# A decoder block on eight cores: maxima laid out block-diagonally, one 512-column shift per bank, and the second stage's instruction order changed

## The chip, the cores and the metric

One Trainium2 chip, all 8 cores. Each core computes 16 of the 128 batch elements. The metric is the device time of the slowest core in microseconds, median over runs.

## What is computed

A decoder layer with norms after each part, on `x` of shape (128, 128, 256) and a context of the same shape, in f32:

```python
x = layernorm(x + self_attention(x))       # 16 heads of 16, bias by relative position, softmax
x = layernorm(x + cross_attention(x, ctx)) # 16 heads of 16, softmax
x = layernorm(x + ffn(x))                  # gate and up 256 -> 704, silu, down 704 -> 256
```

The context of self-attention is reshaped from head-major order, so a row of it mixes batch elements of all 16 tiles of a core. In the feed-forward part, activations and weights are quantised to FP4 in blocks of 16 and dequantised ahead of each product.

## The kernel before

The instructions of each engine are written out by hand, in order, with semaphores between engines. Each engine works its own list through from the top; a wait holds up all that stands behind it. Products that need more than f16 are made of a high and a low half of each operand (`PARTS`, three products).

**First stage** (`for i in range(TILES + 1)` on each engine): self-attention for 16 tiles of one batch element (128 tokens). `scores` are four PSUM banks, bank g holding heads of row group g, four heads of 128 columns in each; `bank[0]` to `bank[3]` are the other four. A tile goes:

- ScalarE writes the relative bias into a pair of banks (`bias`, L607), TensorE adds q times k in one pass (`first_scores(pair)`, L310), DVE takes the maximum of each row and head (`maxima`, L959) into `mx`, one column per head.
- TensorE turns `mx` (`turn`, L343) into `bank[1]`, ScalarE copies it into `mt` (`copy_shift`, L589), heads on partitions and tokens on columns.
- ScalarE writes the bias again, transposed (`seed`, L607), TensorE computes the exact transposed scores (`products`, L320), and subtracts the maxima with matmuls of `negsel` (minus one in one row per head) and `mt` (`shifted`, L327), one of 128 columns for each head.
- ScalarE takes the exponential (L582), TensorE multiplies by v (`attend`, L337), ScalarE copies (`ct`), TensorE turns it back, DVE divides by the denominators (`ctx`).

ScalarE's order in a tile is: seed 0, `ct`, `copy_shift`, seed 1, queries and keys of the next tile, exponentials 0 with the next bias 0 behind them, exponentials 1, the high half of a later x (L597), next bias 1. Between them it prepares weights.

**Second stage** (`for r in range(STEPS)`, 20 steps): a pipeline over tiles. In step r, tile r is at output projection and norm 1 (`o`), tile r-1 at cross-attention scores (`sc`), r-2 at context, output projection and norm 2 (`cx`), r-3 at gate and up (`ga`), r-4 at down and norm 3 (`dn`). TensorE's order in a full step: turn of `x1` (waits for the exponentials, whose bank it takes), `attend` 0, turn of `att`, `attend` 1, query projection, turn of `xq`, turn of `ct`, output projection 1, gate and up of half 0, remainder of the queries (L519), turn of `ctx`, gate and up of half 1, output projection 2 (`wo_n`, L291), `first_scores(0)`, turns of `hq` (L349), `first_scores(1)`, `down(0)`, `down(1)` (L467), turn of the maxima, `products`, `down(2)`, `shifted`. Gate and up write into the same four banks as the scores, so `first_scores(p)` waits for DVE's `h0` or `h1`, the end of `times_up(p)` (L1119), which reads them.

In the same step DVE does `ctx`, the residual of norm 1, `times_gate` (L1113, waits for ScalarE's tanh L697) and `times_up` for both halves, residual and statistics of norm 2 (L1048, L1052, L1056), the maxima, then the norm (L1060) and the rounding to FP4 of `x2` (`xs_c`, `xn_c`, `xm_c`, `xq`) interleaved with that of `h` (`hs`, `tg`, `hm`). ScalarE takes the high half of `xq` (L727), GpSimd the low half (L888). GpSimd also computes `rstd` for each norm, the low half of `x1` (L882), and part of the rounding of `h` (L857, L859, L866).

SP's queue loads `x_o` and `att` two steps ahead and stores y once ScalarE's `output` (L707) has made it; in each step the store stands behind the loads.

In the last steps, where no attention work is left, `stay_warm` gives TensorE matmuls whose result nobody reads (L377).

## Time and profile before

| | |
|---|---|
| median of 3 runs | 512.82 us (512.80 to 514.27) |
| the profiled execution | 512.68 us; span of its slowest core 511.1 us |
| spans of the 8 cores | 506.4 to 511.1 us |
| busy share | TensorE 82%, DVE 76%, ScalarE 65%, GpSimd 38% |
| chain that ended last | PE 38%, DVE 19%, issue 18%, ACT 18% |
| DMA | 19.03 MB, 37 GB/s on average |

The span is from the first to the last instruction of a core. The first stage runs to about 170 us, the second from there to the end. "Idle before" is time in which an engine did nothing before an instruction, with what released it. The granted clock is that of TensorE, as a share of 2.4 GHz. In a timeline, instructions that follow each other can overlap by some tenths of a microsecond, since the start of one does not wait for the last write of another.

### The profile page before, as it was taken

The page shows a single profiled execution, that of the slowest core. Times are in us where ns is not written, and L with a number is a line of the kernel's source. Part 1 is how long each engine was busy: PE and PEld are TensorE (multiplying, and loading weights), DVE is VectorE, ACT ScalarE, POOL GpSimd, SP SyncE. Part 2 cuts the span into 40 slices and gives each one's busy share as a digit, 9 for nine tenths or more (in the row PEclk, how much of TensorE's full clock was granted, in tenths as well). Part 3 has the DMA queues.
Part 4 walks back from the last instruction along what each step waited for, and adds up shares of the span by engine and source line. Part 5 has one row for each costly group of instructions (what it writes and reads, how often), then busy time and mean ns, then how long its engine had stood idle before and what let it go on. Part 6 is the DMA issues. An engine that isn't in the chain of part 4 may idle for free.

```text
span 511.1 us, 17831 instructions; the slowest of 8 cores (506.4 to 511.1 us)
## 1 busy us (share of the span) xinstructions
PE 418.6 (82%) x6116; PEld 318.5 (62%) x6116; DVE 388.6 (76%) x987; ACT 332.9 (65%) x627; POOL 193.8 (38%) x319
## 2 busy tenths in 40 slices
PE   2697888888888978787898888888888898787873
PEld 2486766767666866565676666666666666564542
DVE  3877887878765233759889988999899899887880
ACT  2388888889898666436567666766576666654232
POOL 2113123132101242113466436644654564455421
PEclk9999999999999999889999999999999999998995
DMA  8911111111070210000010011011101100000000
GB/s 227 316 61 23 13 12 24 13 20 17 12 187 12 26 40 24 22 22 3 24 32 24 11 35 33 2 33 34 32 3 34 32 13 1 13 12 5 8 12 21
DMA packets 42327, 19.03 MB, mean 37 GB/s; under 512 B 34048, under 2 KB 40192, under 8 KB 42112
## 3 DMA queue, kind: packets, MB, share of 16 engines
q1 hardware_dynamic: 42240, 17.90, 14.0%
q8 instruction: 51, 0.84, 0.7%
q14 instruction: 36, 0.29, 0.2%
HBM read 13.70 MB, written 4.19 MB: 35 GB/s over the span
## 4 chain that ended last, share of the span: by engine, by line
PE 38%; DVE 19%; issue 18%; ACT 18%; POOL 3%; DMA 2%; ACTq 1%; DVEq 1%; SPq 0%; POOLq 0%
PE scores L297 11%; DVE mx L959 6%; ACT scores L607 6%; ACT e L582 5%; PE work L291 5%; PE work L343 4%; PE work L281 4%; PE scores L310 3%; PE work L349 2%; DMA small_sb<-small 2%; POOL xq L888 2%; ACT q L572 2%; PE scores L349 1%; PE work L467 1%; PE work L337 1%
## 5 line engine op out<-in xcount | busy, mean ns | idle before, releaser
L959 DVE TENSOR_REDUCE mx<-scores 128x8 f32<-128x1024 f32 x64 | 77.3, 1210 | 15.7 <-PE scores L310 15.7
L582 ACT ACTIVATE e<-scores 128x1024 f32<-128x1024 f32 x64 | 63.7, 1022 | 6.3 <-PE scores L327 6.2
L297 PE MATMUL scores<-wgu,xqt 128*128 128x352 f16 x384 | 64.0, 318 | 1.7 <-ACT xqt L740 1.7
L297 PEld LDWEIGHTS scores<-wgu,xqt 128*128 128x128 f16 x384 | 37.8, 99 | 21.7 <-issue 2.3
L572 ACT ACTIVATE q<-work,qk_scale 128x256 f16<-128x256 f32 x96 | 40.1, 471 | 10.5 <-PE work L519 9.7
L467 PE MATMUL work<-wdn,hqt 128*128 128x256 f16 x288 | 38.1, 282 | 9.4 <-ACT hqt L767 9.4
L827 POOL TENSOR_TENSOR wnorm<-wnorm,wmagic 128x384 f32<-128x384 f32 x12 | 12.0, 1000 | 78.1 <-DVE wnorm L1038 78.1
L337 PE MATMUL work<-e,v 128*32 128x128 f32 x1024 | 39.6, 282 | 2.0 <-ACT e L582 1.1
L767 ACT ACTIVATE hqt<-work 128x768 f16<-128x768 f16 x32 | 24.2, 807 | 22.6 <-PE work L349 22.6
L327 PE MATMUL scores<-mt,negsel 128*128 128x128 bf16 x512 | 38.2, 224 | 0.0
L467 PEld LDWEIGHTS work<-wdn,hqt 128*128 128x128 f16 x288 | 26.9, 100 | 16.5 <-issue 11.7
L607 ACT ACTIVATE scores<-bias_kq 128x1024 f32<-128x1024 f32 x32 | 32.8, 1023 | 6.1 <-DVE mx L959 6.1
L589 ACT ACTIVATE mt<-work 128x128 bf16<-128x128 f32 x32 | 8.9, 278 | 40.3 <-PE work L343 40.3
L607 ACT ACTIVATE scores<-bias_qk 128x1024 f32<-128x1024 f32 x32 | 32.8, 1024 | 3.3 <-DVE bias_kq L993 1.8
L327 PEld LDWEIGHTS scores<-mt,negsel 128*128 128x128 bf16 x512 | 30.9, 100 | 4.1 <-issue 0.4
L337 PEld LDWEIGHTS work<-e,v 128*32 128x32 f32 x1024 | 26.0, 111 | 10.0 <-issue 8.2
L888 POOL TENSOR_TENSOR xq<-xq 128x256 f16<-128x256 f32 x16 | 10.7, 670 | 52.9 <-ACT xq L727 52.9
L281 PE MATMUL work<-xt_a,wself 128*128 128x128 f16 x384 | 29.6, 231 | 0.0
L859 POOL TENSOR_TENSOR hq<-tg,hs 128x352 f32<-128x352 f32 x30 | 26.3, 876 | 6.3 <-POOL tg L857 6.0
L857 POOL TENSOR_TENSOR tg<-tg,hm 128x352 f32<-128x352 f32 x30 | 27.9, 932 | 1.4 <-DVE tg L1100 1.4
L320 PE MATMUL scores<-q,k 32*128 32x128 f16 x768 | 28.2, 220 | 0.1
L882 POOL TENSOR_TENSOR x<-x,x 128x256 f16<-128x256 f32 x16 | 11.1, 697 | 42.8 <-ACT x L781 42.8
(162 smaller groups left out, 1081.7 us busy)
## 6 DMA issues: line engine op xcount, KB each, us to landing
wraw<-w_ffn SPq DMA_DIRECT2D x3, 768.0 KB, 15.2
xt_a<-xt SPq DMA_DIRECT2D x4, 512.0 KB, 14.5
x_o<-x SPq DMA_DIRECT2D x16, 128.0 KB, 2.3
ctx_dram<-ctx SPq DMA_DIRECT2D x16, 128.0 KB, 3.0
wraw<-ctxt SPq DMA_DIRECT2D x4, 512.0 KB, 5.9
att<-ctx_dram SPq DMA_DIRECT2D x16, 128.0 KB, 2.4
out<-y_sb SPq DMA_DIRECT2D x16, 128.0 KB, 1.7
wself<-w_self SPq DMA_DIRECT2D x2, 512.0 KB, 7.4
```

Source lines behind the costliest of these rows:

```text
L281: ins = pe.matmul(to[:, cols], w[:, w_part, c // KC, kc, (c % KC) * P:(c % KC + 1) * P], src[:, x_part, kc, :], start=(not biased and kc = ...
L297: ins = pe.matmul(to[:, 0:width], lhs[:, x_part, c, :], w(w_part, c), start=(c == 0 and n == 0), stop=(c == KC - 1 and n == len(PARTS) - 1))
L320: pe.matmul(scores[:, g, idx * P:(idx + 1) * P], k[:, k_part, :], q[:, q_part, :], start=not seeded and idx == 0 and n == 0, stop=False, s ...
L327: ins = pe.matmul(scores[:, g, idx * P:(idx + 1) * P], negsel[:, g * PER_BANK + idx, :], t.mt[:, :], start=False, stop=True, skip_group_ch ...
L337: ins = pe.matmul(to[c0:c0 + ROWS, (h // 4) * P:(h // 4 + 1) * P], a.v[:, side, h, :], a.e[:, g, idx, :], start=True, stop=True)
L467: ins = pe.matmul(bank[0][:, 0:D], hqt16[:, h_part, c * P:(c + 1) * P], wdn[:, w_part, c, :], start=(n == 0 and c == 0), stop=(n == len(PA ...
L572: ins = act.activation(flat(a.q[:, side, part, m, :, :]), src[:, 0:KC * P], ACT.Copy, scale=qk_scale[:, m:m + 1])
L582: act.activation(t.e[:, 2 * pair:2 * pair + 2, :, :].rearrange("p g h n -> p (g h n)"), scores[:, 2 * pair:2 * pair + 2, :].rearrange("p g ...
L607: return act.activation(scores[:, 2 * pair:2 * pair + 2, :].rearrange("p g (h n) -> p (g h) n", n=P), table[:, :].unsqueeze(1).broadcast_t ...
L857: link(pool.tensor_tensor(tg[:, half, :], tg[:, half, :], hm[:, half, :], ALU.subtract))
L859: pool.tensor_tensor(blocks(hq[:, half, :]), blocks(tg[:, half, :]), spread(hs[:, half, 0, :]), ALU.mult).then_inc(s["hf" + str(half)], 1)
L959: dve.tensor_reduce(t.mx[:, 2 * pair:2 * pair + 2, 0:PER_BANK], scores[:, 2 * pair:2 * pair + 2, :].rearrange("p g (h k) -> p g h k", k=P) ...
```

## The change

1. `mx` becomes bf16 and holds, for head n of each group, a block of 128 columns in which the maximum of group g stands in column 32 g + n and all else is zero. It is turned with four transposes of 128 columns, and `mt` has 4 x 128 columns: row 32 g + n holds the maxima of head n of group g in column block n only. `shifted` is then one matmul per bank: 32 rows of minus one times the 32 rows of `mt` of that group, 512 columns. `negsel` and its semaphore go; `ident_bf` (DVE) and `minus` (GpSimd) come.
2. TensorE, second stage: the turn of `att` moves to the top of the step, `up` of half 1 behind `first_scores(0)`, `down(2)` behind `shifted`.
3. ScalarE, second stage: `cn_n` ahead of the low queries; `output` of the tile before behind the `hqt` copies; `mt` and `v` behind `x1` and its high half.
4. DVE, second stage: `maxima 0` right behind the residual of norm 2, then `times_up(1)`, then the statistics.

```diff
-        negsel = sb("negsel", [P, H, P], BF16)
+        ident_bf = sb("ident_bf", [P, P], BF16)
+        minus = sb("minus", [P, P], BF16)
...
-        a.mx = sb("mx", [P, GROUPS, ROWS])
-        a.mt = sb("mt", [P, P], BF16)
+        a.mx = sb("mx", [P, PER_BANK * (P + 1)], BF16)
+        a.mt = sb("mt", [P, PER_BANK * P], BF16)
...
             def shifted(t, pair):
 
+                for g in (2 * pair, 2 * pair + 1):
+                    r = slice(ROWS * g, ROWS * (g + 1))
+                    ins = pe.matmul(scores[:, g, :], minus[r, :], t.mt[r, :], start=False, stop=True,
+                                    skip_group_check=True)
+                return ins
+
+            def turn_maxima(to):
+
                 for idx in range(PER_BANK):
-                    for g in (2 * pair, 2 * pair + 1):
-                        ins = pe.matmul(scores[:, g, idx * P:(idx + 1) * P], negsel[:, g * PER_BANK + idx, :],
-                                        t.mt[:, :], start=False, stop=True, skip_group_check=True)
+                    ins = pe.transpose(to.bitcast(BF16)[:, idx * P:(idx + 1) * P], a.mx[:, idx * P:(idx + 1) * P],
+                                       ident_bf[:, :])
                 return ins
...
-                    turn(bank[1], flat(a.mx[:, :, :]), 1).then_inc(s["mt_ps_a"], 1)
+                    turn_maxima(bank[1]).then_inc(s["mt_ps_a"], 1)
...
+                if o is not None:
+                    pe.wait_ge(s["att_in" + str(o % 2)], 16 * (o // 2 + 1))
+                    at_least(pe, "mt_b", before(r, SCORES))
+                    turn(bank[1], att[:, o % 2, :], KC).then_inc(s["cn_ps_o"], 1)
                 if sc is not None:
                     pe.wait_ge(s["x1_split"], sc + 1)
...
-                if o is not None:
-                    pe.wait_ge(s["att_in" + str(o % 2)], 16 * (o // 2 + 1))
-                    at_least(pe, "mt_b", before(r, SCORES))
-                    turn(bank[1], att[:, o % 2, :], KC).then_inc(s["cn_ps_o"], 1)
...
-                    gate_up(0)
+                    gate_or_up(0, 0)
+                    gate_or_up(1, 0)
...
-                    gate_up(1)
+                    gate_or_up(0, 1)
...
                     first_scores(0)
+                if ga is not None:
+                    gate_or_up(1, 1)
...
-                if dn is not None:
-                    down(2).then_inc(s["down_c"], 1)
                 if sc is not None:
                     pe.wait_ge(s["mt_b"], sc + 1)
                     shifted(a, 0).then_inc(s["score_b0"], 1)
                     shifted(a, 1).then_inc(s["score_b1"], 1)
+                if dn is not None:
+                    down(2).then_inc(s["down_c"], 1)
...
-                act.activation(t.mt[:, :], src[:, 0:P], ACT.Copy).then_inc(s["mt_" + n], 1)
+                act.activation(t.mt[:, :], src.bitcast(BF16)[:, 0:PER_BANK * P], ACT.Copy).then_inc(s["mt_" + n], 1)
...
                 if ga is not None:
                     gate_tanh(0)
+                if cx is not None:
+                    copy_normalised(nb, "n", bank[2], cx)
                 if sc is not None:
                     act.wait_ge(s["q_rest_b"], sc + 1)
                     copy_queries(0, bank[3], 1).then_inc(s["q_low_b"], 1)
-                if cx is not None:
-                    copy_normalised(nb, "n", bank[2], cx)
...
-                if tile_of(r - 1, DOWN) is not None:
-                    output(tile_of(r - 1, DOWN))
...
-                if sc is not None:
-                    copy_shift(a, "b", sc, bank[1])
-                    at_least(act, "pv_b", sc - 1)
-                    act.activation(a.v[:, sc % 2, :, 0:HD], v_b[:, sc, :].rearrange("p (h d) -> p h d", h=H),
-                                   ACT.Copy).then_inc(s["v_b"], 1)
+                if tile_of(r - 1, DOWN) is not None:
+                    output(tile_of(r - 1, DOWN))
                 if o is not None:
...
                 if sc is not None:
+                    copy_shift(a, "b", sc, bank[1])
+                    at_least(act, "pv_b", sc - 1)
+                    act.activation(a.v[:, sc % 2, :, 0:HD], v_b[:, sc, :].rearrange("p (h d) -> p h d", h=H),
+                                   ACT.Copy).then_inc(s["v_b"], 1)
...
+            pool.memset(minus[:, :], -1.0)
...
+                at = t.mx.rearrange("p (i c) -> p i c", c=P + 1)[:, :, 0:P].rearrange("p i (g r) -> p g i r", r=ROWS)
+                dve.tensor_reduce(at[:, 2 * pair:2 * pair + 2, :, 0],
...
+            dve.tensor_copy(ident_bf[:, :], ident)
...
-                if ga is not None:
-                    times_up(1, gated)
-
...
                     summed_n = residual(bank[2], x1[:, cx % 3, :], nb)
-                    halves_n = half_stats(nb, summed_n)
-
                 if sc is not None:
                     maxima(a, "b", 0, sc)
+                if ga is not None:
+                    times_up(1, gated)
                 if cx is not None:
+                    halves_n = half_stats(nb, summed_n)
                     stats(nb, "n", halves_n)
                 if sc is not None:
                     maxima(a, "b", 1, sc)
```

## Rows read from the trace of the kernel before

**Rows 1.** Busy time by stretch: PE, PEld, DVE, ACT, POOL, granted clock, DMA share, GB/s.

```profile
60.00:90.00 30.00, 25.65 (x496) 21.04 (x496) 24.20 (x53) 26.04 (x42) 7.53 (x9) 1.00 0.13 16
...
501.00:506.00 5.00, 4.00 (x18) 2.57 (x18) 0.42 (x1) 0.93 (x2) 0.00 (x0) 0.50 0.08 26
```

**Rows 2.** Timeline of ScalarE, first stage: start, us, instruction, idle before it.

```profile
79.87 0.59 ACT L659 ACTIVATE ct<-work 128x512 f32<-128x512 f32 x1
81.66 0.28 ACT L589 ACTIVATE mt<-work 128x128 bf16<-128x128 f32 x1 [1.19 <-PE work L343]
81.83 1.02 ACT L607 ACTIVATE scores<-bias_kq 128x1024 f32<-128x1024 f32 x1
```

**Rows 3.** Timeline of TensorE, the turn of the maxima in the same tile.

```profile
81.21 0.30 PE L343 MATMUL work<-small_sb,mx 128*128 128x128 f32 x1 [0.32 <-issue]
```

**Rows 4.** Timeline of ScalarE, the same copy in tiles 1 and 15.

```profile
35.35 0.28 ACT L589 ACTIVATE mt<-work 128x128 bf16<-128x128 f32 x1 [0.47 <-PE work L343]
...
166.36 0.28 ACT L589 ACTIVATE mt<-work 128x128 bf16<-128x128 f32 x1 [0.88 <-PE work L343]
```

**Rows 5.** Timeline of TensorE, second stage: an early step and a steady one.

```profile
215.10 0.58 PE L349 MATMUL scores<-ident,x 128*128 128x128 f16 x4 [0.62 <-POOL x L882]
...
377.47 0.38 PE L349 MATMUL scores<-ident,xq 128*128 128x128 f16 x4 [0.68 <-POOL xq L888]
...
381.12 0.38 PE L343 MATMUL work<-small_sb,ctx 128*128 128x128 f32 x2
381.33 1.95 PE L297 MATMUL scores<-wgu,xqt 128*128 128x352 f16 x12
```

**Rows 6.** Timeline of ScalarE, second stage.

```profile
371.31 0.59 ACT L707 ACTIVATE x<-r_o,shift_o,rstd_o 128x256 f32<-128x256 f32 x1
...
382.55 0.47 ACT L697 ACTIVATE th<-scores 128x352 f32<-128x352 f32 x1
```

**Rows 7.** Timeline of DVE, second stage.

```profile
372.68 0.81 DVE L1091 TENSOR_SCALAR xm_c<-xn_c 128x256 uint32<-128x256 uint32 x1
...
376.19 0.51 DVE L1069 TENSOR_REDUCE hs<-hh 128x22 f32<-128x352 f32 x1
...
383.11 0.52 DVE L1113 SCALAR_TENSOR_TENSOR hh<-th,scores 128x352 f32<-128x352 f32 x1 [0.71 <-ACT th L697]
...
384.44 0.42 DVE L1048 TENSOR_TENSOR r_n<-work,x 128x256 f32<-128x256 f32 x1 [0.18 <-PE work L291]
...
385.31 1.21 DVE L959 TENSOR_REDUCE mx<-scores 128x8 f32<-128x1024 f32 x1
```

**Rows 8.** Timeline of GpSimd, second stage.

```profile
236.92 0.67 POOL L888 TENSOR_TENSOR xq<-xq 128x256 f16<-128x256 f32 x1 [3.74 <-ACT xq L727]
...
372.66 0.67 POOL L882 TENSOR_TENSOR x<-x,x 128x256 f16<-128x256 f32 x1 [2.72 <-ACT x L781]
376.55 0.67 POOL L888 TENSOR_TENSOR xq<-xq 128x256 f16<-128x256 f32 x1 [3.21 <-ACT xq L727]
...
446.39 0.67 POOL L888 TENSOR_TENSOR xq<-xq 128x256 f16<-128x256 f32 x1 [3.29 <-ACT xq L727]
...
463.38 0.67 POOL L888 TENSOR_TENSOR xq<-xq 128x256 f16<-128x256 f32 x1 [5.96 <-ACT xq L727]
```

**Rows 9.** Groups of instructions by line: a ScalarE copy of 512 f16 columns.

```profile
L722 ACT ACTIVATE xt_b<-scores 128x512 f16<-128x512 f16 x16 | 9.6, 601 | 0.1
```

**Rows 10.** Timeline of GpSimd at the start.

```profile
10.91 3.60 POOL L817 TENSOR_TENSOR negsel<-small_sb,neg_one 128x2048 bf16<-128x2048 f32 x1
```

**Rows 11.** Timelines at the end: one ScalarE row, then three of TensorE.

```profile
499.93 0.60 ACT L707 ACTIVATE y_sb<-r_f,shift_f,rstd_f 128x256 f32<-128x256 f32 x1 [3.52 <-POOL shift_f L842]
...
490.29 2.12 PE L467 MATMUL work<-wdn,hqt 128*128 128x256 f16 x18 [0.74 <-ACT hqt L767]
...
498.40 0.83 PE L349 MATMUL work<-ident,hq 128*128 128x128 f16 x12 [1.24 <-DVE mv_f L1056]
501.37 4.00 PE L467 MATMUL work<-wdn,hqt 128*128 128x256 f16 x18 [2.13 <-ACT hqt L767]
```

More of the change, by code:

```diff
@@ L454, in _, with gate_or_up @@
                 o, sc, cx, ga, dn = (tile_of(r, stage) for stage in range(5))
-                def gate_up(half):
-                    for kind, name in enumerate(("gate", "up")):
-                        at = kind * I + half * HALF
-                        by_token_split(scores[:, 2 * half + kind, :], xqt16,
-                                       lambda part, c: wgu[:, part, c, at:at + HALF], HALF)\
-                            .then_inc(s[name + str(half)], 1)
+                def gate_or_up(kind, half):
+                    at = kind * I + half * HALF
+                    by_token_split(scores[:, 2 * half + kind, :], xqt16,
+                                   lambda part, c: wgu[:, part, c, at:at + HALF], HALF)\
+                        .then_inc(s[("gate", "up")[kind] + str(half)], 1)
                 def down(n):
@@ L808, in _ @@
             pool.memset(eps[:, :], EPS)
-            pool.memset(a.mx[:, :, :], 0.0)
+            pool.memset(minus[:, :], -1.0)
+            pool.memset(a.mx[:, :], 0.0)
             pool.memset(a.v[:, :, :, HD + 1:ROWS], 0.0)
@@ L814, in _ @@
             low_of_x(0)
-            pool.wait_ge(s["first_in"], 16)
-            pool.tensor_tensor(negsel[:, :, :].rearrange("p (g n) k -> p g n k", g=GROUPS),
-                               ident.rearrange("p (g r) -> p g r", r=ROWS)[:, :, 0:PER_BANK].unsqueeze(3)
-                               .broadcast_to([P, GROUPS, PER_BANK, P]),
-                               neg_one[:, :].unsqueeze(2).unsqueeze(3).broadcast_to([P, GROUPS, PER_BANK, P]),
-                               ALU.mult).then_inc(s["negsel_done"], 1)
             low_of_x(1)
```

7 lines of the change are left out of this document (3 added, 4 removed).

## The prediction

> **How the profile was read.** First the granted clock and the busy shares by stage [rows 1]: in the first stage TensorE runs at full clock and ScalarE is busy 26.0 of 30 us, in the last down projection the granted clock is 0.50, the lower of the two levels (1.2 GHz). Then the timeline of each engine over one tile of the first stage and one step of the second, beside the chain of waits, to see which engine is waited for at each point.
>
> **What bounds the first stage.** In each tile ScalarE's work is a ring. It idles 1.19 us before the copy of the turned maxima (`mt`), because TensorE has not turned them yet; from there it runs without a gap through bias write, query and key copies, two exponentials and the bias of the next tile, and only that bias lets TensorE write the last first-pass scores, DVE reduce them and TensorE turn the maxima [rows 2, 3]. The copies of `mt` of tiles 1 and 15 start at 35.35 and 166.36 us: 14 periods of 9.36 us [rows 4]. So a microsecond added anywhere from the turn to the last bias write is a microsecond of the span, once a tile. TensorE's shift matmuls are not in the ring: ScalarE is busy with other things while they run.
>
> **What bounds the second stage.** Its steps are 17.46 us apart: the low half of `xq` starts on GpSimd at 236.92 and at 446.39 us, 12 steps later [rows 8]. The ring is: `xq` from DVE, its halves on ScalarE and GpSimd, TensorE's turn of it at 377.47 (TensorE had idled 0.68 us for it), gate and up projections, the second tanh on ScalarE at 382.55, then DVE from 383.11 (idle 0.71 us for that tanh) through residual, maxima, norm and rounding to the next `xq` [rows 5, 6, 7]. Shift, exponentials, attention and down projection lie beside it: TensorE's 0.68 us of waiting is what they could grow by.
>
> DVE's part of the ring is lengthened by GpSimd. `xm_c` took 0.81 us where it started 0.02 us after GpSimd's low half of `x1` (372.66 for 0.67 us) and ended 0.16 us after it. The reduction at 376.19 met GpSimd's `xq` at 376.55 and took its usual 0.51 us [rows 7, 8]. In the one step without that GpSimd operation (446.39 to 463.38) the step is 16.99 us, 0.47 us less than the mean [rows 8]. The Trainium skill (SBUF — State Buffer, the rules of the port pair that DVE and GpSimd share) calls this an exclusive lock, and says that reductions never contend for it. Both rows agree with it. If reductions did wait, what part 4 takes off for this (0.27 us a step, 3.5 us in all) would not come.
>
> **1. Maxima block by block, first stage.** Removed: one f32 turn of 128 columns, 0.30 us [rows 3]. Added: four bf16 turns; the nearest row is four f16 turns at 0.38 us [rows 5]. Plus 0.08 us. The copy `mt` grows from 128 to 512 columns: 0.28 us [rows 2] against 0.60 us for the same engine copying 512 columns of f16 from PSUM [rows 9]. Plus 0.32 us. Nothing hides either, since both are in the ring: 0.40 us a tile, 15 times = **+6.0 us**. Bounds: nothing for the turn and 0.2 for the copy (+3.0), 0.45 together (+6.8); I take the rows, whose shapes are the same.
>
> The shift itself goes from 8 matmuls of 128 columns a pair to 2 of 512 on 32 rows each. Its columns are the same in number; if two row groups run side by side, it is about 0.3 us shorter a pair. That counts only where TensorE is the last to finish: in the first tile (low clock, exponentials waiting for it) about -0.3 instead of +0.4, already left out of the 15, and behind the last tile, where products and shifts run back to back: -0.5. Together **-0.8 us**. Bounds: -1.5, and 0 if they do not overlap.
>
> **2. Start.** GpSimd no longer builds `negsel`, 3.60 us from 10.91, so done at 14.5 [rows 10]. In the chain of waits this stretch is a DMA and DVE work on the bias tables, with nothing of GpSimd. So of the bounds, 0 and -3.6 us, I take **0**. The extra DVE copy of `ident` is hidden in DVE's wait for a DMA there.
>
> **3. Second stage, first steps.** ScalarE now makes `x1` ahead of `mt`. In the first step with scores `x1` is not early, so `mt` waits about 1.1 us for it and, less the shorter shift and the moved turn of `att`, the step loses about 0.25 us. Two steps later TensorE waits 0.62 us for `x1` (215.10, in a stretch at the low clock) [rows 5]: that wait goes, and the turn of `att` (0.4 us; more at this clock) has left this place for the gap ahead of it. -1.0. Together **-0.75 us**; bounds +0.6 and -3, the latter if TensorE does not fall to the low clock at all.
>
> **4. Second stage, 13 steady steps.** In the times of the step that starts at 377.47:
> - `cn_n` is copied ahead of the low queries, but it must wait for its turn, which ends at 381.50 [rows 5]. With some 0.15 us to ScalarE, 0.3 for the copy and 0.73 for the two query copies, the tanh starts at about 382.67, not 382.55 [rows 6]. DVE begins `times_gate(1)` at 383.23, not 383.11.
> - `wo_n` runs ahead of half the 12 gate and up matmuls of 1.95 us [rows 5], so DVE no longer waits for it (0.18 us [rows 7]). Residual, maxima 0 (from 384.20, not 385.31 [rows 7]), then `times_up(1)`, which ends at 385.84.
> - `first_scores(1)` overwrites the banks that `times_up(1)` reads: it used to follow it by far, now TensorE waits for it. Behind that wait stand `first_scores(1)`, `down(0)` and `down(1)`. Released at about 386.1, with 0.4 for the 8 matmuls and 0.1 to DVE, maxima 1 starts at 386.6 instead of 386.52: **+0.07 us** a step. The down projection waits for `hqt` until about then anyway.
> - `x1` and its halves come ahead of `mt` (L707 stood at 371.31, behind `mt` and `v` [rows 6]). After the `hqt` copies and the moved output, `x1_high` ends about 1.7 us earlier in the step and GpSimd's low half runs beside two DVE reductions instead of beside `xm_c`; only the last 0.1 us reaches L1074. Of the collision (0.42 us on average, 17.46 less a clean step of 17.04) about 0.15 is left: **-0.27 us** a step.
> - `mt` is 0.32 us longer and comes later, but the shift is some 0.6 us shorter and `down(2)` (0.8 us) stands behind it, so the exponentials start about 0.7 us earlier; that widens TensorE's slack ahead of `xq` and gives nothing. Cover gone, the slack of 0.68 us would have to be used up first. `output` comes 3 us later in the step, and SP's loads of `x_o` and `att` queue behind its store; they are needed a full step later.
>
> Sum -0.20 us a step, 13 times: **-2.6 us**. Bounds: -0.42 a step (collision gone, no wait) and +0.30 (collision stays, the new wait costs four times what I find): -5.5 to +3.9.
>
> In the last step with a cross-attention tile DVE waits for `wo_n` and then for GpSimd's rstd; `wo_n` comes one `up` half earlier, `times_up(1)` fills the wait: **-0.35 us**.
>
> **5. The end.** In the last step `output` of tile 14 waits for GpSimd's shift (3.52 us idle) and runs at 499.93, and the two `hqt` copies stand behind it, though TensorE had turned the first half of the 12 pieces by about 499.0 (498.40 and 0.83 for all); so `down` starts at 501.37 and its 18 matmuls take 4.00 us, against 2.12 for the same 18 at 490.29 [rows 11]. With `output` behind, the first copy starts at about 499.05 and `down` at 499.95: -1.4 us. TensorE's pause ahead of it is then 0.7 us, as long as the 0.74 ahead of the `down` that kept the full clock [rows 11], so I take its 2.12 us: -1.9 more. **-3.3 us**; bounds -1.4 and -3.8.
>
> **Sum.** +6.0 -0.8 +0 -0.75 -2.6 -0.35 -3.3 = **-1.8 us**. The profiled execution took 512.68 us with a span of 511.1, 1.6 us outside it, and stands 0.14 us below the median shown, 512.82. So 512.7 - 1.8 = **510.9 us**, 0.37% less. What a measurement of this kernel can tell from no change is about 0.3%, 1.5 us: below 511.3 is faster, above 514.4 slower.
>
> **Rivals.**
> 1. *The last down projection stays at the low clock.* For it: TensorE still pauses 1.24 us, works 0.83 and pauses again. Against: the step before had a longer pause and kept its clock. Then only 1.4 of the 3.3 us come: 512.8, the same.
> 2. *The collision goes completely and the new wait is hidden*, if `x1` comes 0.1 us earlier than I place it: -5.5 instead of -2.6, 508.0.
> 3. *Slower: maxima 1 becomes late.* Maxima 0, `times_up(1)`, `first_scores(1)` and maxima 1 are now in series across two engines, all behind a tanh that ScalarE serves 0.12 us later, while GpSimd's operation merely meets another DVE instruction. For it: I find the series 0.07 us late already. Against: 0.27 us of collision lie on the other side. At +0.30 us a step it gives +3.9 instead of -2.6: 517.4. It decides from +0.07 us a step on (13 x 0.27 = 3.5 us above the forecast is 514.4).
> 4. *The shift does not do what it says:* the 512-column matmuls run one after another. As the shift is off both rings, only the 0.8 us of part 1 go: 511.7.
>
> **Chances.** Forecast 0.45, rival 1 0.15, rival 2 0.15, rival 3 0.20, rival 4 0.05. Of the forecast's own spread (508.5 to 513.5: the bounds of parts 1, 3 and 5) a third lies above 511.3. Faster 0.47 (0.30 + 0.15 + 0.02), slower 0.22 (rival 3 and a little of rival 1), same 0.31. For 8 in 10 the range takes rival 2 in on one side and the nearer half of rival 3 on the other: 507.0 to 516.0.
>
> **What would show it.** First stage: `mt` about 0.60 us, its starts 9.76 us apart. Second: L888 of GpSimd 17.25 us apart, `xm_c` at 0.29 us in every step, an idle time of TensorE of 0.2 to 1 us ahead of `first_scores(1)` released by DVE's `hh`, maxima 1 within 0.1 us of its old place. End: the last 18 `down` matmuls in 2.1 us, starting about 1.5 us after the turn ahead of them. Wrong it would be if the first stage's ring grows by less than 0.3 us a tile (then faster), or if maxima 1 starts later in the step by 0.3 us (then slower).

## The result: 1% slower, and the profile after

The changed kernel takes 518.12 us (median of 4 runs, 517.70 to 520.77) against 513.41 us for the kernel before in the same session: ratio 1.0101, interval 1.0063 to 1.0140. The forecast was 510.9 with a range up to 516.0, so the time went the other way than forecast and lies outside the range. The profiled execution took 518.09 us, its slowest core (core 4) has a span of 516.5 us; the 8 spans lie between 511.1 and 516.5.

To see where, each core is cut at three marks: ScalarE's copy `mt` of tile 1, that of tile 15, and the first and last low half of `xq` on GpSimd. A *period* below is the time from one start of `mt` in the first stage to the next. All in us:

| stretch | predicted | before, median core | after, median core | difference | slowest core: before, after, difference |
|---|---|---|---|---|---|
| start to `mt` 1 | -0.3 | 35.8 | 35.3 | -0.5 | 35.3, 35.0, -0.4 |
| `mt` 1 to 15, 14 periods | +5.6 | 131.0 | 139.3 | +8.3 | 131.0, 143.9, +12.9 |
| `mt` 15 to first `xq` | -0.85 | 50.8 | 52.1 | +1.2 | 50.9, 52.0, +1.1 |
| first to last `xq` | -2.95 | 261.2 | 258.2 | -3.0 | 263.4, 258.0, -5.3 |
| last `xq` to the end | -3.3 | 28.7 | 27.6 | -1.1 | 30.6, 27.6, -3.0 |

(The predicted column is the prediction's own terms laid on these marks: 14 of the 15 copies in the second row, the fifteenth with the -0.5 and -0.75 in the third.) On the slowest core the miss is in the second and third rows, less 2.4 us that the fourth gave back; on the median core the last row misses by 2.2 us too.

Windows of core 4 after; columns as in [rows 1]:

```profile
60.00:90.00 30.00, 25.35 (x429) 18.72 (x423) 22.60 (x51) 25.62 (x40) 7.51 (x9) 0.91 0.15 17
90.00:120.00 30.00, 27.13 (x435) 19.98 (x429) 22.82 (x51) 25.31 (x39) 7.51 (x9) 0.84 0.12 14
120.00:150.00 30.00, 25.84 (x436) 19.33 (x435) 21.51 (x45) 25.98 (x42) 5.68 (x7) 0.91 0.13 15
150.00:160.00 10.00, 5.92 (x110) 4.38 (x110) 3.85 (x5) 9.01 (x15) 0.67 (x1) 0.98 0.90 216
506.00:511.00 5.00, 2.96 (x30) 2.37 (x30) 0.74 (x4) 2.00 (x3) 1.00 (x3) 1.00 0.08 26
```

The granted clock was 1.00 from 60 to 170 us on all 8 cores before ([rows 1] has the first 30 us of one of them). Now it is 0.84 to 0.91 on this core; over 60 to 150 us the 8 cores have 0.89 to 0.96. At the end, where it was 0.50 on the slowest core, it is 1.00. The busy time of TensorE on core 4 is hardly below the 25.65 us of before, but that is because its matmuls take longer at the low clock. A core that still has the full clock in the same window, core 7, shows how much lighter the stage has become:

```profile
60.00:90.00 30.00, 24.19 (x451) 17.86 (x441) 23.31 (x52) 25.98 (x40) 8.02 (x10) 1.00 0.14 16
```

ScalarE's timeline of core 4, first stage (start, us, instruction, idle before it), answers [rows 2, 4]:

```profile
34.97 0.60 ACT L598 ACTIVATE mt<-work 128x512 bf16<-128x512 bf16 x1 [1.87 <-PE work L335]
...
74.16 0.60 ACT L598 ACTIVATE mt<-work 128x512 bf16<-128x512 bf16 x1 [1.27 <-PE work L335]
...
84.36 0.60 ACT L598 ACTIVATE mt<-work 128x512 bf16<-128x512 bf16 x1 [1.06 <-PE work L335]
...
178.89 0.60 ACT L598 ACTIVATE mt<-work 128x512 bf16<-128x512 bf16 x1 [0.97 <-PE work L335]
```

The shift of a pair before, on TensorE, and then TensorE's timeline of core 4 after, which answers [rows 3]:

```profile
82.22 0.62 PE L327 MATMUL scores<-mt,negsel 128*128 128x128 bf16 x8
```

```profile
73.63 0.38 PE L335 MATMUL work<-ident_bf,mx 128*128 128x128 bf16 x4 [0.36 <-DVE mx L964]
...
74.90 0.39 PE L328 MATMUL scores<-mt,minus 32*128 32x512 bf16 x2
...
78.29 1.49 PE L298 MATMUL work<-wself,xt_a 128*128 128x256 f16 x6
79.71 0.60 PE L311 MATMUL scores<-k,q 32*128 32x128 f16 x8
81.66 0.40 PE L311 MATMUL scores<-k,q 32*128 32x128 f16 x8
...
159.65 0.58 PE L351 MATMUL work<-small_sb,ct 128*128 128x128 f32 x2 [2.87 <-issue]
```

The copy takes 0.60 us and the turn 0.38, as forecast. The undisturbed periods are 9.85 and 9.73 us where they were 9.45 and 9.33: +0.40, as forecast. But the period from 74.16 to 84.36 is 10.20 us. In it the granted clock is at its low level from 77.7 to 81.1 us: `first_scores` at 79.71 took 0.60 us, where the 8 matmuls of the other pair took 0.40 at 81.66. It also started late, because the projection ahead of it (L298, the 6 matmuls at 78.29) took 1.49 us. The first maxima of DVE wait for them. The same on core 7, in the same tile (its `mt` starts at 73.79) and at full clock, with DVE's row of core 4 ahead of it:

```profile
80.43 1.23 DVE L964 TENSOR_REDUCE mx<-scores 128x8 bf16<-128x1024 f32 x1 [1.92 <-PE scores L311]
```

```profile
77.64 0.82 PE L298 MATMUL work<-wself,xt_a 128*128 128x256 f16 x6
79.02 1.23 DVE L964 TENSOR_REDUCE mx<-scores 128x8 bf16<-128x1024 f32 x1 [0.88 <-PE scores L311]
```

So DVE's first maxima start 6.27 us behind the start of `mt` instead of 5.23 us, and of this 1.04 us 0.47 us reach the next `mt` (10.20 against 9.73 us). And ahead of 159.65 TensorE stood for 2.87 us.

A step of the second stage, core 4: TensorE, ScalarE, DVE and GpSimd, one fence each; they answer [rows 5 to 8]. From the start of `xq` to maxima 1 it is like all of the 12 steps counted below, within 0.01 us; as a whole it is the one long one among them (17.55 us).

```profile
387.27 0.38 PE L357 MATMUL scores<-ident,xq 128*128 128x128 f16 x4 [1.40 <-POOL xq L892]
...
395.65 0.40 PE L311 MATMUL scores<-xt_a,q 32*128 32x128 f16 x8 [0.16 <-DVE hh L1125]
```

```profile
392.45 0.47 ACT L706 ACTIVATE th<-scores 128x352 f32<-128x352 f32 x1
...
396.66 0.60 ACT L716 ACTIVATE y_sb<-r_f,shift_f,rstd_f 128x256 f32<-128x256 f32 x1
397.15 0.60 ACT L716 ACTIVATE x<-r_o,shift_o,rstd_o 128x256 f32<-128x256 f32 x1
```

```profile
393.86 1.22 DVE L964 TENSOR_REDUCE mx<-scores 128x8 bf16<-128x1024 f32 x1
394.99 0.51 DVE L1125 TENSOR_TENSOR hh<-hh,scores 128x352 f32<-128x352 f32 x1
...
396.16 1.23 DVE L964 TENSOR_REDUCE mx<-scores 128x8 bf16<-128x1024 f32 x1
...
398.58 0.63 DVE L1080 TENSOR_SCALAR xs_c<-xs_c 128x16 f32<-128x16 f32 x1
...
400.20 0.29 DVE L1097 TENSOR_SCALAR xm_c<-xn_c 128x256 uint32<-128x256 uint32 x1
```

```profile
249.10 0.67 POOL L892 TENSOR_TENSOR xq<-xq 128x256 f16<-128x256 f32 x1 [4.38 <-ACT xq L736]
...
386.35 0.67 POOL L892 TENSOR_TENSOR xq<-xq 128x256 f16<-128x256 f32 x1 [4.38 <-ACT xq L736]
...
398.51 0.67 POOL L886 TENSOR_TENSOR x<-x,x 128x256 f16<-128x256 f32 x1 [1.35 <-ACT x L785]
...
455.53 0.67 POOL L892 TENSOR_TENSOR xq<-xq 128x256 f16<-128x256 f32 x1 [4.38 <-ACT xq L736]
472.20 0.67 POOL L892 TENSOR_TENSOR xq<-xq 128x256 f16<-128x256 f32 x1 [5.99 <-ACT xq L736]
```

Twelve steps from 249.10 to 455.53 take 17.20 us on average (17.46 before, 17.25 forecast); the usual one takes 17.21 us, where the usual one before took 17.33. `xm_c` takes 0.29 us, but the TENSOR_SCALAR on `xs_c` now takes 0.63 us right behind the start of GpSimd's low half of `x1` at 398.51. DVE before, in the step behind the one of [rows 7], where that low half ran at 390.36:

```profile
389.03 0.16 DVE L1074 TENSOR_SCALAR xs_c<-xs_c 128x16 f32<-128x16 f32 x1
...
390.24 0.29 DVE L1091 TENSOR_SCALAR xm_c<-xn_c 128x256 uint32<-128x256 uint32 x1
390.64 0.57 DVE L1096 TENSOR_SCALAR xm_c<-xm_c 128x256 f32<-128x256 f32 x1
```

The collision has moved. It had also been read off an unusual step: on this core `xm_c` (L1091) took 0.81 us in one step alone. In the usual step it was the next instruction, L1096, that took 0.57 us instead of 0.29, a loss of 0.28 us and not of 0.52.

The end, TensorE of core 4, answers [rows 11]:

```profile
507.03 0.83 PE L357 MATMUL work<-ident,hq 128*128 128x128 f16 x12 [1.53 <-DVE mv_f L1062]
508.63 2.13 PE L473 MATMUL work<-wdn,hqt 128*128 128x256 f16 x18 [0.77 <-ACT hqt L774]
```

Down starts 1.60 us after the turn ahead of it (2.97 before) and takes 2.13 us, on all 8 cores. Before, the last down took 4.00, 3.70 and 3.01 us on three cores and 2.12 on five, so the forecast -1.9 could come only on three of them, the slowest among these.

### The profile page after: what moved, and what is told of

Read it like the earlier page. It is cut to its first block, busy times and chain, and to the rows that moved or that the text cites. A ratio compares the mean times of both kernels' runs of the same rounds, so it can differ in the third digit from the quotient of the medians.

```text
span 516.5 us, 17254 instructions; the slowest of 8 cores (511.1 to 516.5 us)
## 1 busy us (share of the span) xinstructions
PE 418.2 (81%) x5828; PEld 304.8 (59%) x5828; DVE 385.1 (75%) x988; ACT 340.5 (66%) x627; POOL 190.2 (37%) x319
## 4 chain that ended last, share of the span: by engine, by line
PE 38%; DVE 24%; issue 19%; ACT 11%; POOL 3%; DMA 2%; DVEq 1%; ACTq 0%; SPq 0%; POOLq 0%
PE scores L298 8%; DVE mx L964 6%; PE work L292 5%; PE work L282 4%; PE work L345 3%; PE work L298 3%; PE scores L311 3%; PE work L351 2%; ACT e L591 2%; ACT scores L616 2%; DMA wself<-w_self 2%; POOL xq L892 2%; PE scores L321 2%; DVE hh L1125 2%; ACT q L581 1%
## 5 line engine op out<-in xcount | busy, mean ns | idle before, releaser
L964 DVE TENSOR_REDUCE mx<-scores 128x8 bf16<-128x1024 f32 x64 | 78.4, 1227 | 27.8 <-PE scores L311 27.2
L298 PE MATMUL scores<-wgu,xqt 128*128 128x352 f16 x384 | 66.2, 317 | 1.6 <-ACT xqt L749 1.6
L298 PEld LDWEIGHTS scores<-wgu,xqt 128*128 128x128 f16 x384 | 36.7, 99 | 21.8 <-issue 2.3
L345 PE MATMUL work<-e,v 128*32 128x128 f32 x1024 | 42.8, 312 | 1.8 <-ACT e L591 0.8
L473 PE MATMUL work<-wdn,hqt 128*128 128x256 f16 x288 | 36.3, 273 | 4.4 <-ACT hqt L774 4.4
L345 PEld LDWEIGHTS work<-e,v 128*32 128x32 f32 x1024 | 31.0, 125 | 9.6 <-issue 7.0
L598 ACT ACTIVATE mt<-work 128x512 bf16<-128x512 bf16 x32 | 19.1, 596 | 21.8 <-PE work L335 21.8
L811 POOL TENSOR_TENSOR xt_a<-xt_a 128x256 f16<-128x256 f32 x16 | 10.7, 670 | 47.3 <-ACT xt_a L606 47.3
L1119 DVE SCALAR_TENSOR_TENSOR hh<-th,scores 128x352 f32<-128x352 f32 x32 | 16.5, 516 | 15.0 <-ACT th L706 15.0
L282 PEld LDWEIGHTS work<-xt_a,wself 128*128 128x128 f16 x384 | 27.3, 106 | 0.0
```

The costliest lines, as they stand in the source:

```text
L282: ins = pe.matmul(to[:, cols], w[:, w_part, c // KC, kc, (c % KC) * P:(c % KC + 1) * P], src[:, x_part, kc, :], start=(not biased and kc = ...
L298: ins = pe.matmul(to[:, 0:width], lhs[:, x_part, c, :], w(w_part, c), start=(c == 0 and n == 0), stop=(c == KC - 1 and n == len(PARTS) - 1))
L345: ins = pe.matmul(to[c0:c0 + ROWS, (h // 4) * P:(h // 4 + 1) * P], a.v[:, side, h, :], a.e[:, g, idx, :], start=True, stop=True)
L473: ins = pe.matmul(bank[0][:, 0:D], hqt16[:, h_part, c * P:(c + 1) * P], wdn[:, w_part, c, :], start=(n == 0 and c == 0), stop=(n == len(PA ...
L964: dve.tensor_reduce(at[:, 2 * pair:2 * pair + 2, :, 0], scores[:, 2 * pair:2 * pair + 2, :].rearrange("p g (h k) -> p g h k", k=P), AX_X, ...
```

## The experiments

The kernel before ran beside each of them, 513.6 to 514.1 us as a median; ratios are to it. Each run has a short name (e1 to e16), by which it is called further down.

**Halves of the change.** Two kernels: the kernel before with parts 2 to 4 of the change, and with part 1 alone.

> The kernel before with the second stage's new order alone: maxima, turn, copy and shift as before. If the loss lies in the first stage (one more 0.4 us a tile in ScalarE's ring, and a lower granted clock behind it), this gains what the order gives: some 0.2 to 0.3 us in each of 13 steps and some 3 us at the end, so 506 to 508 us against 513. If the new order is what costs (first scores waiting for times_up), it is slower than before.

> The kernel before with the new maxima, copy and shift alone, in the old order. If the loss lies in the first stage, 519 to 525 us, with the copies of the maxima 9.85 us apart at full clock and 10.1 to 10.2 where the granted clock is low. If the order is what costs, it stays within 3 us of before.

Order only (e1): 509.52 us, ratio 0.9917 (0.9888 to 0.9946). Maxima only (e2): 528.08 us, 1.0284 (1.0250 to 1.0317). Both are slower than was expected of them, e1 by 1.5 us and e2 by 3 us. With the order alone the usual period is as before (9.45 us, clock 1.00 from 60 to 150 us), the usual step is 17.21 us and all last downs take 2.12 us. With the maxima alone the clock falls in the first stage as in the changed kernel, and the second stage loses too: first to last `xq` 265 us on the median core, the end 30.0. The order is a gain of 0.8%, the maxima are the loss.

The two do not add: the order takes 4.5 us off the old maxima and 10.0 us off the new ones. In the old order the usual step is 17.53 us with the new maxima and 17.33 with the old; in the new order it is 17.21 with either. So the wider copy `mt` lies beside the second stage's ring only in the new order, as the prediction had it there. What passes it on in the old order is open.

**Is it the clock?** Idle matmuls behind the shift of the first stage of the changed kernel; and, for the opposite, a longer ring with the old shift in the kernel before.

```diff
                     shifted(a, 1).then_inc(s["score_a1"], 1)
+                    stay_warm(ones[:, :], ones[:, :], 12)
```

> The changed kernel with 12 matmuls of 128 columns, whose result nobody reads, after each tile's second shift in the first stage, where TensorE waits anyway. If the granted clock falls there because TensorE has too little to do, it is 1.00 again between 60 and 150 us, the periods are 9.85 us throughout, and the time is 2 to 3 us below the changed kernel. If it falls for another reason, clock and time stay.

Measured (e3): 514.65 us, 1.0012 (0.9992 to 1.0031), 3.5 us less than the changed kernel. The 12 matmuls take 0.84 us. A window of its core 4:

```profile
60.00:90.00 30.00, 26.78 (x499) 20.20 (x489) 23.34 (x52) 25.98 (x42) 7.63 (x10) 1.00 0.15 17
```

The clock is 1.00 from 60 to 170 us, the 14 periods together are 136.8 us on every core (136.6 to 136.9) where they scattered from 137.3 to 143.9. More work made the kernel faster.

```diff
                     copy_shift(a, "a", i, bank[1])
+                    act.activation(idle[:, :], small_sb[:, 0:2 * P], ACT.Copy)
                     seed(1)
```

> The kernel before with one more ScalarE copy of 256 columns between the copy of the maxima and the second bias write of each tile of the first stage, some 0.3 us. It lengthens ScalarE's ring as the new copy does and leaves TensorE's work as it was. If the ring alone is the 0.4 us a tile, the copies of the maxima are 9.75 us apart instead of 9.44 and the time is 4 to 5 us above before, at a granted clock of 1.00. If the longer period is also what lowers the clock, it falls here as well, and the time is 7 us or more above before. If it takes the lighter shift too, it stays at 1.00.

Measured (e6): 522.05 us, 1.0161 (1.0120 to 1.0202), 7.9 us above before, where 4 to 5 were expected of the ring alone. Periods of 9.75 us with the clock at 1.00 from 60 to 150 us on all 8 cores: a longer ring alone does not lower it. What it does cost beyond 14 x 0.31 = 4.3 us is, on 6 of 8 cores, one period of 11.2 to 13.0 us around tile 14, and on the median core 2 us in the second stage and 1.5 us at the end whose place I did not find.

**Which property of the shift?** The new shift over all 128 rows (minus one in the group's 32 rows, zero elsewhere, set by DVE), without idle work; and the 12 idle matmuls over 32 rows.

```diff
-                    ins = pe.matmul(scores[:, g, :], minus[r, :], t.mt[r, :], start=False, stop=True,
+                    ins = pe.matmul(scores[:, g, :], minus[:, g, :], t.mt[:, :], start=False, stop=True,
```

> The changed kernel, with the shift of each bank as one matmul of 512 columns over all 128 rows (minus one in the 32 rows of that group, zero elsewhere), not over 32 rows. Its time on TensorE was 0.39 us a pair with 32 rows and should be about 0.5 us, since the two matmuls of a pair no longer run side by side. Theory A, the fall of the clock belongs to the light shift: with all rows the granted clock is 1.00 from 60 to 150 us as with the twelve idle matmuls, periods 9.85 and 9.73 us throughout, and the time about 515. Theory B, it is the 0.46 us of TensorE work a tile that is gone: 0.2 us of it come back, which is not enough, the clock is 0.85 to 0.95 again, and the time 517 to 518. The ring is not touched in either.

> The changed kernel with twelve idle matmuls of 128 columns behind the shift in the first stage, as in the run that brought the clock back, but over 32 rows in place of 128. Theory A, what the rows hold counts: the clock falls as in the changed kernel, 0.85 to 0.95 in 60 to 150 us, and the time is 517 to 518. Theory B, only the time that TensorE is occupied counts: the clock is 1.00 and the time about 514.7, as with 128 rows.

All rows (e13): 514.23 us, 1.0023 (0.9986 to 1.0060). 32-row idle work (e14): 513.94 us, 0.9992 (0.9972 to 1.0011). TensorE in the first stage of e13:

```profile
84.27 0.59 PE L327 MATMUL scores<-mt,minus 128*128 128x512 bf16 x2
86.01 0.60 PE L327 MATMUL scores<-mt,minus 128*128 128x512 bf16 x2
```

and a window of its core 4:

```profile
90.00:120.00 30.00, 24.91 (x441) 18.29 (x443) 22.78 (x51) 25.97 (x42) 7.69 (x10) 1.00 0.14 16
```

The pair takes 0.59 us, not 0.39: the two row groups did run side by side, and one after the other they keep the clock (1.00 from 60 to 150 us on all 8 cores). The ring is that of the changed kernel, so this run shows the lighter shift as the cause of the low clock in the first stage. The first run came out as theory A said, but it gives back 0.4 us of TensorE work a tile, twice what I had allowed it, so it does not exclude B. The second came out as theory B said: idle work over 32 rows keeps the clock as well (0.94 to 1.00 in 60 to 90 us, 1.00 from there to 170 us). Both fit a loss of TensorE's work by 0.4 us a tile; that the 32-row form as such matters is not supported.

The third row of the table, `mt` 15 to the first `xq`, is mostly the clock as well. In e14 three cores have the full clock throughout this stretch and take 51.2 us; on the other five it falls once (0.97 on average) and they take 52.2 to 52.3 us. Six cores of the changed kernel take 52.0 to 52.1 us; the two on which it is low for longer take 53.0 and 53.1. Where it falls matters too: in the kernel before it fell near the end of this stretch on three cores, which took no longer for it (50.7 to 50.9 us). But the lighter shift of the first stage is not shown to be the cause there: e3, with the full clock up to 170 us, takes 51.6 to 53.7 us. `attend` beside the first steps shows the low clock, in the order-only kernel (core 4) and then in the changed one (core 2):

```profile
201.98 1.22 PE L337 MATMUL work<-e,v 128*32 128x128 f32 x32
```

```profile
209.20 1.94 PE L345 MATMUL work<-e,v 128*32 128x128 f32 x32
```

The granted clock was 1.00 in the 10 us around the one; around the other it was 0.91 from 205 to 210 us and 0.75 from 210 to 215.

**The stop of TensorE.** The changed kernel with one load of the context in each of tiles 12 to 15.

```diff
-                if i == PIECES:
+                if i >= PIECES:
                     sp.wait_ge(s["wq_rounded"], PIECES)
-                    for n in range(TILES // XT_LOAD):
+                    for n in range(i - PIECES, i - PIECES + 1):
```

> The changed kernel with the four loads of the context (0.5 MB each) issued one a tile in tiles 12 to 15 and not all in tile 12. On two cores TensorE stood for 2.6 to 2.9 us there with nothing that the profile shows to wait for. If that is the instructions' own fetch behind the loads, no core has a period of 13.6 us and the slowest core gains 3 to 4 us. If not, the stop comes again and the time stays.

Measured (e4): 517.07 us, 1.0045 (1.0019 to 1.0071), 1 us less than the changed kernel and not 3 to 4. No period is over 11.8 us, but the low clock hides what is left. The same edit where the clock is full is e11, below.

**ScalarE's order in the first stage.** `seed(1)` ahead of the copy `mt`, on the order-only kernel and on the changed one.

```diff
-                    copy_shift(a, "a", i, bank[1])
                     seed(1)
+                    copy_shift(a, "a", i, bank[1])
```

> The new order of the second stage with the old maxima, and in the first stage ScalarE's second bias write ahead of the copy of the maxima. The bias write needs only DVE's maxima, so it would fill the 1.2 us in which ScalarE waits for TensorE's turn. If the ring is as I read it, the periods fall from 9.44 to about 8.7 us and the time to some 498 us. If TensorE or DVE set the period instead, they stay near 9.4 and the time at 509.5.

> The changed kernel with ScalarE's second bias write ahead of the copy of the maxima in the first stage. The turn (0.08 us longer) is then hidden and only the 0.32 us of the copy is left in the ring: periods of about 9.0 us, the time 507 us or less. If the denser tile keeps TensorE's clock up, it is 1.00 throughout and the time nearer 504.

With the old maxima (e5): 502.40 us, 0.9772 (0.9712 to 0.9833), most periods 8.8 to 8.9 us (8.78 on average where nothing disturbs them). With the new ones (e7): 510.39 us, 0.9925 (0.9899 to 0.9951), most periods 8.9 to 9.05 us where the clock is full, of 10.1 and more where it is not (0.83 to 0.89 from 90 to 150 us on the slowest core). They are 4.4 and 3.4 us slower than expected, and the denser tile did not keep the clock up. ScalarE's idle time ahead of `mt` takes in the bias write. The copy is then 0.22 us a tile dearer (9.05 against 8.83 in the same tile) instead of 0.40.

> The new order of the second stage, the old maxima, the first stage's second seed ahead of mt, and the four loads of the context (0.5 MB each) issued one a tile in tiles 12 to 15, not all in tile 12. Theory: the period of 11 to 12 us that some cores show in tile 14 is TensorE standing while all four loads run; spread, no core shows a period over 10.3 us there and the slowest core gains 1 to 2 us: 500.5 to 501.5 against 502.4 of the same kernel with the loads together. Rival: the stop comes from the clock or from the weights' turn, not from the loads; then one or more cores still show a period over 11 us and the time stays at 502.4, within 0.5 us.

> The changed kernel with the first stage's second seed ahead of mt, twelve idle matmuls behind the shift in the first stage, and the four context loads one a tile. Theory: what the new maxima cost is the ring (0.3 to 0.4 us a tile with the wider copy partly hidden behind the seed, 0.22 us as the periods of 9.05 against 8.83 show) and the clock; with the clock kept at 1.00 the periods are 9.05 us in all tiles, and the time is that of the old maxima with the same order, seed and loads plus 15 x 0.22 = 3.3 us plus 1 us of the transition: about 505.5. Rival: with the seed first TensorE has no free time ahead of the turn and the idle matmuls lengthen the period (9.3 us or more): 508 or more.

e11: 500.88 us, 0.9744 (0.9719 to 0.9769); the 14 periods are 122.9 us on all 8 cores, none over 9.4, where e5 had 122.9 to 125.9.

The times of e5 and e11 do not differ beyond their intervals; it is the traces that show the stop. There are 14 of kernels with the four loads together, before and after included. In 11 of them, on 30 cores in all, TensorE stands for 1.0 to 2.9 us around tile 14 with nothing to wait for. In the four traces with the loads spread (e4, e11, e12, e16) none of the 32 cores has. So the stop belongs to the four loads (0.90 of the DMA engines' time in 150 to 160 us above), and not to the new maxima: e6, e9 and others with the old ones have it. Nor does the low clock bring it on, since in the kernels with the old maxima it starts at full clock. What TensorE then waits for no row shows.

e12, the changed kernel with all three edits: 504.03 us, 0.9811 (0.9787 to 0.9835), most periods 8.9 to 9.05 us, together 125.9 us on every core, within 0.1. With the first stage's clock and the stop taken out, the new maxima cost 3.15 us over the old.

**What in the new order gains?** `x1` ahead of `mt` and `v` alone; `output` behind the `hqt` copies alone; both with the seed first.

> The kernel before with one edit, in ScalarE's second stage: x1 and its high half ahead of the copy of the maxima and of v. If the gain of a steady step is GpSimd's low half of x1 moved away from DVE's xm_c, the steps (starts of GpSimd's xq) go from a mean of 17.46 to 17.1 to 17.25 us and xm_c takes 0.29 us in each. If the gain comes from the order of wo_n and the maxima, they stay at 17.3 to 17.8.

> The kernel before, with one edit: in a step of the second stage ScalarE makes the output of the tile before behind the two copies of hqt, not ahead of them. Theory (the end term of the prediction, -3.3 us): in the last step the copies of hqt no longer wait for an output that waits for GpSimd's shift, so the last down projection starts about 1.4 us earlier and keeps the full clock; its 18 matmuls take 2.1 us, not 4.0, and the time from the last low half of xq to the end falls by 2.5 to 3.3 us; the steady steps stay at 17.46 us; 509.5 to 510.5 against 513 to 513.4. Rival: the end falls by 1.4 us alone and the 18 matmuls still take 4.0 us, because the clock fell for the pauses ahead of it and not for the output: about 512.

> The kernel before with three edits of ScalarE's order alone: x1 and its high half ahead of mt and v, and the output behind the copies of hqt, both in the second stage, and in the first stage the seed of banks 2 and 3 ahead of the copy mt. No change of the maxima, of TensorE's order or of DVE's. Theory: all of the gain of the new order per step is the collision of GpSimd's low half of x1 with DVE's xm_c, and all of its gain at the end is the output; the moves on TensorE and DVE add nothing. Then steps of 17.1 us as with the x1 move alone, a tail like that of the changed kernel, a first stage with periods of 8.83 us, and 501 to 502.5 us, no more than the 502.4 of the full new order with the seed first. Rival: the moves on TensorE and DVE are worth something in the first steps and the last ones (the turn of att, down(2) behind the shift); then 504 to 506.

e8, a single run and so without an interval: 508.84 us, steps of 17.06 us with four longer ones (17.13 to 17.83), 0.27 us below the usual step before. e9: 512.18 us, 0.9967 (0.9950 to 0.9984); the end is 27.3 to 27.6 us on seven cores, 28.9 on core 4, where the last down takes 3.70 us; on three others the down of the tile ahead takes 3.4 to 3.6. So the output gives 1.1 to 1.4 us everywhere, and on the clock its rival is nearer. The whole new order does not settle the clock either: in the order-only and the changed kernel all last downs take 2.12 us, but in e5 three cores, in e11 four and in e16 three have an end of 28.9 to 29.0 us and a last down of 3.70 to 3.79. e10: 502.88 us, 0.9765 (0.9732 to 0.9798), as e5 with the full new order, within the intervals. DVE and GpSimd of e8, core 4:

```profile
383.45 0.51 DVE L1069 TENSOR_REDUCE hs<-hh 128x22 f32<-128x352 f32 x1
383.87 0.17 DVE L1074 TENSOR_SCALAR xs_c<-xs_c 128x16 f32<-128x16 f32 x1
```

```profile
382.96 0.67 POOL L882 TENSOR_TENSOR x<-x,x 128x256 f16<-128x256 f32 x1 [0.48 <-ACT x L776]
```

Here the operation lies beside the two reductions, and neither they nor `xs_c` behind them are lengthened. In the new order it starts later against DVE, because `output` stands ahead of it and maxima 1 come earlier, and meets `xs_c` (0.63 us). That suggests one more edit:

```diff
-                if tile_of(r - 1, DOWN) is not None:
-                    output(tile_of(r - 1, DOWN))
                 if o is not None:
...
                         copy_keys_values("first x1")
+                if tile_of(r - 1, DOWN) is not None:
+                    output(tile_of(r - 1, DOWN))
```

> The new order of the second stage with the old maxima, and one more edit: ScalarE makes x1 and its high half ahead of the output, directly behind the copies of hqt. GpSimd's low half of x1 then starts 0.5 us earlier. In the new order it starts 0.07 us before DVE's TENSOR_SCALAR on xs_c ends its wait, which takes 0.63 us instead of 0.16. Theory: 0.47 us of collision are still in every steady step of the new order; earlier by 0.5 us the GpSimd operation lies beside the two reductions, xs_c takes at most 0.3 us, and the steady step falls from 17.21 to 16.75 to 16.9 us; 13 steps give 4 to 6 us: 504 to 505.5 against 509.5. Rival: the operation, earlier, meets the TENSOR_SCALAR that makes x (0.40 us) instead and lengthens it as much; then the step stays at 17.1 to 17.3 and the time at 509 to 510.

> The same edit on the best kernel so far (new order, old maxima, second seed of the first stage ahead of mt, context loads one a tile; 500.9 us). Theory: again 4 to 6 us less, 495 to 497. Rival: 500 to 501.5, since the collision only moves.

e15: 506.64 us, 0.9865 (0.9829 to 0.9901), 2.9 us below e1 and not 4 to 6; on six of its 8 cores (three of 8 in e1) the last step with scores takes 17.9 to 18.1 us instead of 16.67, which no experiment explains. e16: **496.52 us, 0.9666 (0.9635 to 0.9697)**, the fastest of all, 3.3% below the kernel before. The usual step is 16.80 us in both (17.21 in e1). That also corrects what e10 seemed to say. With `x1` moved alone the usual step is 17.06 us (e8); with the moves on TensorE and DVE added, and nothing met, it is 16.80. So these moves are worth 0.26 us a step, and the collision with `xs_c` had hidden it. DVE and GpSimd of e15, core 4:

```profile
384.19 0.51 DVE L1071 TENSOR_REDUCE hs<-hh 128x22 f32<-128x352 f32 x1
384.62 0.16 DVE L1076 TENSOR_SCALAR xs_c<-xs_c 128x16 f32<-128x16 f32 x1
```

```profile
384.06 0.67 POOL L884 TENSOR_TENSOR x<-x,x 128x256 f16<-128x256 f32 x1 [0.87 <-ACT x L776]
```

Reductions take their usual 0.42 and 0.51 us beside GpSimd's operation, and a TENSOR_SCALAR takes 0.63 us behind its start. The Trainium skill (SBUF — State Buffer, Who interferes with whom) says that a reduction never contends with GpSimd for the shared port pair, and that a `tensor_scalar` can, the second to start being blocked until the first is done. These runs agree with it.

## Why the prediction was wrong, point by point

**Part 1, the ring: the mechanism right, the sum too small.** +0.40 us a tile was exact; e13, where the clock is full, has 136.5 us for the 14 periods, 5.5 over before (5.6 forecast). The step that failed is the one that put the shift aside: "TensorE's shift matmuls are not in the ring", so that a shorter shift counts only in the first and behind the last tile. The shift did become shorter, 0.39 us a pair instead of 0.62 (0.23 us, where about 0.3 was forecast). But this took away work that had kept TensorE at full clock (e13), and matmuls ahead of DVE's maxima (L298 at 78.29, 1.49 instead of 0.82 us, and `first_scores` at 79.71, 0.60 instead of 0.40) then ran at the low one and lengthened the ring. On the median core this is 139.3 - 136.5 = 2.8 us; on the slowest, core 4, 143.9 - 136.5 = 7.4 us, of which one stopped period of 13.86 us is 4.0. The stop is a cost of the four loads and not of the change; that it fell on the slowest core here is bad luck. I treated the clock as open at the end only, and as given in the first stage, where 1.00 stood in the row I read first [rows 1]. The Trainium skill (TensorE: Matmul & The Clock Gate, Part 1) says that the slower clock is the default and that recent activity of the array lifts it; the runs with idle work agree with it.

**Part 1, behind the last tile, and part 3.** -0.5 and -0.75 were forecast, +0.4 for one copy: -0.85. Measured +1.2. The shorter shift did bring TensorE 0.27 us earlier than in the order-only kernel to its next wait for DVE's `xt_a` (9.97 instead of 10.24 us behind the start of `mt` 15, core 4), but that wait ends at 10.56 instead of 10.48 us, so nothing of it was left. The order alone moves this stretch by 0.0 us (50.8 us in e1), so the -0.75 did not exist. And the clock fell in it: about 1.0 us by e14. The rest is open.

**Part 2, start.** 0 forecast, -0.5 on the median core, within what the cores differ.

**Part 4, the steady step.** -0.20 forecast, -0.25 measured on the slowest cores, near by luck: both parts were wrong and made up for each other. From the start of `xq` to maxima 1 it is 9.81 us (396.16 less 386.35), not 10.05 as I placed it and 9.97 before: -0.16 instead of +0.07. The wait for `times_up(1)` is there (0.16 us) and the series through it is shorter than I added it up. From maxima 1 on, the collision was to fall by 0.27 us and fell by 0.10: it hit `xs_c`. I had the operation beside two reductions with 0.1 us reaching into the next instruction, and took that 0.1 for the price; but the TENSOR_SCALAR that began 0.07 us behind GpSimd's start was not done before GpSimd was (399.21 and 399.18). The 0.42 us of collision that I started from also stood on the mean step; the usual step before was 17.33, 0.27 us above that of e8, and the sign I gave, `xm_c` at 0.29 in every step, held in all steps but one already before. Rival 3 (maxima 1 late) did not come.

**Part 5, the end.** The output gave 1.1 to 1.4 us (1.4 forecast), the full clock 0.9 to 1.9 us on the three cores that had lost it. -3.3 against -3.0 on the slowest core. I read only the slowest core; the five that had kept the clock had only 1.1 us to gain. And the clock term is in part luck: the pause ahead of the last down is 0.77 us on every core in e5, e9, e11 and e16 as in the changed kernel, and yet it takes 3.70 to 3.79 us on some and 2.12 us on the others. So the length of this pause does not decide it; what does is open.

**What the rivals missed.** Three were about the second stage and the end. The fourth was about the shift, but only as a gain that might not come: it priced the two matmuls one after another at +0.8 us. e13 is that case, and it is 3.9 us faster than the changed kernel (514.23 against 518.12, ratios 1.0023 and 1.0101). None asked what a stage at full clock loses if TensorE is given less to do.

## What to carry to other kernels

Before taking work from an engine that is not the bottleneck, ask what that work keeps up: here 0.4 us a tile fewer of TensorE took the full clock from parts of the whole stage, and the repair was the slower form of the same operation or 12 matmuls that nobody reads. Where a copy is widened in a ring, look for what can be done in the idle time ahead of it (the second seed, -0.6 us a tile). For an operation of GpSimd beside DVE, look up which DVE instruction starts just behind it, on several cores and steps (one step alone misled here), and place it beside reductions: 0.4 us a step hung on 0.5 us of position.

## What had not been expected of the hardware

- The granted clock of the first stage (60 to 150 us) went from 1.00 to between 0.89 and 0.96 on all 8 cores for a shift of 0.39 instead of 0.62 us a pair, and back to 1.00 with 0.59 us a pair.
- Two matmuls of 512 columns on different 32-row groups take 0.39 us together, on all rows 0.59 us.
- TensorE stood for 1.0 to 2.9 us with nothing to wait for in the profile while 2 MB were loaded, on 30 cores of 14 traces; with one load a tile it did not occur on any of 32.
